# Quarter matmuls, GpSimd additions and shared statistics in the x1 stage of a four-layer convolution kernel

### What does this kernel compute?

```
def _gn(v, G=8):            # normalise over pairs of channels and all pixels
    g = v.reshape(B, G, 2, H, W)
    return ((g - mean(g)) / sqrt(var(g) + 1e-5)).reshape(v.shape)

# layer 0: a 1x1 convolution over 16 channels, leaky ReLU, scaled by its own range
y = einsum('bchw,oc->bohw', _gn(x), W2) + b
y = where(y >= 0, y, 0.1 * y)
x1 = x + (y - min(y)) / (max(y) - min(y) + 1e-8)      # min, max per image and channel
# layer 1: 2-D real FFT of _gn(x1), a 3x3 complex convolution of the spectrum, inverse FFT, added to x1
# layers 2 and 3: two 3x3 convolutions (the first on an 8-bit grid), each added to its input
```

### Which lines change?

- In both passes each mixing matmul becomes quarter matmuls of 64 contraction rows by 64 outputs. The zero quarters are left out. In the first pass two tiles are mixed together, the second one with its two halves exchanged, and one VectorE reduction covers both tiles.
- The row sums of tile j-8 are issued behind the mixing of tile j, also as two quarter matmuls, in the other two quarters of the array. Their weights are a constant, loaded once, and GpSimd no longer builds them.
- For three tiles of four, ScalarE writes the ReLU part to SBUF and GpSimd adds it to X; VectorE adds the fourth, and no longer sums while it adds. The constant k0 is no longer added to the tiles; it enters through the statistics and the edge row.
- The statistics of x1: squares on ScalarE for two tiles of four, `bn_stats` on VectorE for the other two, one group of four behind. The sum comes from the row sums.
- Behind the stage ScalarE copies the row sums out of PSUM, a small matmul (`join`) joins the two halves of the row sums, and one more small matmul carries the mean.

```diff
@@ gpsimd @@
-                    def sum_weights(b, j, k, first):
-                        if not first:
-                            pool.wait_ge(sum_done, b * J + j - 1)
-                        nc.gpsimd.tensor_tensor(sumw[:, k, 0:3], chanmask..., trig..., ALU.mult).then_inc(sumw_ready, 1)
+                    def add_relu(b, j, k):
+                        pool.wait_ge(leaky_done, b * J + j + 1)
+                        nc.gpsimd.tensor_tensor(Xf[:, j], Xf[:, j], rl[:, k], ALU.add).then_inc(added_pool, 1)
...
+                        with pool.Fori(0, J // 4) as g:
+                            for k in BY_POOL:                      # BY_POOL = {0: 1, 1: 2, 3: 3}
+                                add_relu(b, g * 4 + k, k)
@@ scalar @@
+                    def leaky(b, g, k):
+                        dst = pM[:, k] if k == 2 else rl[:, k]
+                        if k != 2:
+                            act.wait_ge(added_pool, b * (J // 4 * 3) + g * 3 - 3 + BY_POOL[k] + 3)
+                        act.wait_ge(lin_done, b * J + g * 4 + k + 1)
+                        nc.scalar.activation(dst, pM[:, k], ACT.Relu, bias=relu_b[:, :], scale=relu_s[:, :]).then_inc(leaky_done, 1)
+                    def squares(b, g, k):
+                        act.wait_ge(added_pool, b * (J // 4 * 3) + g * 3 + BY_POOL[k] + 3)
+                        act.wait_ge(sq_done, b * (J // 4 * 2) + g * 2 + k + 1)
+                        nc.scalar.activation(unused[:, k], Xf[:, g * 4 + k], ACT.Square, bias=shift[:, :],
+                                             accum_out=sq1[:, k, bass.ds(g, 1)]).then_inc(sq_done, 1)
...
+                        with act.Fori(1, J // 4) as g:
+                            for k in range(4):
+                                leaky(b, g, k)
+                            for k in range(2):
+                                squares(b, g - 1, k)
...
+                        act.wait_ge(sum_done, b * J + J)
+                        nc.scalar.activation(es[:, :], pE[:, :], ACT.Identity, accum_out=rows[:, 0:1]).then_inc(rows_ready, 1)
                         act.wait_ge(norm1_ready, b + 1)
+                        act.wait_ge(edge_done, b + 1)
@@ tensor @@
+                    def quarter(dst, left, j, r, c, start, stop):
+                        return nc.tensor.matmul(dst[c * HP:(c + 1) * HP], left, Xf[r * HP:(r + 1) * HP, j], start=start, stop=stop)
+                    def mixing(r):
+                        return mix0s[r * HP:(r + 1) * HP, r * HP:(r + 1) * HP]
+                    def mix_pair(b, i):
+                        wait_alone(pe, y_free, b * (J // 2) + i + 1, passed)
+                        for t in range(2):
+                            for r in range(2):
+                                m = quarter(pM[:, 2 * (i % 2) + t], mixing(r), 2 * i + t, r, r ^ t, True, True)
+                        m.then_inc(y_done, 1)
+                    def mix(b, j):
+                        k = j % 4
+                        if j < 4:
+                            wait_alone(pe, y_free, (b + 1) * (J // 2) + 2, passed)
+                        elif k == 2:
+                            wait_alone(pe, added_dve, b * (J // 4) + j // 4, passed)
                         else:
+                            wait_alone(pe, leaky_done, b * J + j - 3, passed)
+                        for r in range(2):
+                            m = quarter(pM[:, k], mixing(r), j, r, r, True, True)
+                        m.then_inc(y_done, 1)
+                    def row_sums(b, j):
+                        ...
+                        for r in range(2):
+                            m = quarter(pE[:, :], sumw[r * HP:(r + 1) * HP, j], j, r, 1 - r, j == 0, j == J - 1)
+                        m.then_inc(sum_done, 1)
...
-                        with pe.Fori(1, J // 4) as g:
-                            for k in range(4):
-                                mix(b, 1, g * 4 + k, k)
-                                row_sums(b, g * 4 + k - 2, k % 2, False, False)
+                        for j in range(J):
+                            mix(b, j)
+                            if j >= 8:
+                                row_sums(b, j - 8)
+                        for j in range(J - 8, J):
+                            row_sums(b, j)
+                        pe.wait_ge(rows_ready, b + 1)
+                        nc.tensor.matmul(pT[:, :], join[:, :], es[:, :], start=True, stop=True).then_inc(edge_done, 1)
@@ vector @@
-                    def x1_tile(b, j, k):
-                        dve.wait_ge(leaky_done, b * J + j + 1)
-                        nc.vector.scalar_tensor_tensor(out=Xf[:, j], in0=pM[:, k], scalar=k0[:, :], in1=Xf[:, j],
-                                                       op0=ALU.add, op1=ALU.add,
-                                                       accum_out=sum1[:, bass.ds(j, 1)]).then_inc(x1_done, 1)
+                    def x1_tile(b, g):
+                        dve.wait_ge(leaky_done, b * J + g * 4 + 3)
+                        nc.vector.tensor_tensor(Xf[:, g * 4 + 2], pM[:, 2], Xf[:, g * 4 + 2], ALU.add).then_inc(added_dve, 1)
+                    def x1_moments(b, g):
+                        dve.wait_ge(added_dve, b * (J // 4) + g + 1)
+                        nc.vector.bn_stats(stats_1[:, g, 0], Xf[:, g * 4 + 2])
+                        dve.wait_ge(added_pool, b * (J // 4 * 3) + g * 3 + 3 + 3)
+                        nc.vector.bn_stats(stats_1[:, g, 1], Xf[:, g * 4 + 3]).then_inc(bn_done, 1)
...
-                            for k in range(4):
-                                j = g * 4 + k
-                                dve.wait_ge(y_done, b * 2 * J + j + 1)
-                                nc.vector.tensor_reduce(tmax[:, bass.ds(j, 1)], pM[:, k], AX, ALU.max)
-                                nc.vector.tensor_reduce(tmin[:, bass.ds(j, 1)], pM[:, k], AX, ALU.min).then_inc(y_free, 1)
+                            for k in range(2):
+                                i = g * 2 + k
+                                pair = pM[:, 2 * k:2 * k + 2].rearrange("p a w -> p (a w)")
+                                dve.wait_ge(y_done, b * Y_IMAGE + i + 1)
+                                nc.vector.tensor_reduce(tmax[:, bass.ds(i, 1)], pair, AX, ALU.max)
+                                nc.vector.tensor_reduce(tmin[:, bass.ds(i, 1)], pair, AX, ALU.min).then_inc(y_free, 1)
...
                         with dve.Fori(1, J // 4) as g:
                             for k in range(4):
-                                x1_linear(b, g * 4 + k, k)
-                                x1_tile(b, g * 4 + k - 1, (k - 1) % 4)
+                                x1_linear(b, g, k)
+                            x1_moments(b, g - 1)
+                            x1_tile(b, g)
```

More of the change, by code:

```diff
@@ L62, in tables @@
     t["bandmask"] = (s1[:, None] == np.arange(BANDS)[None, :]).astype(np.float32)
-    t["chanmask"] = (c1[:, None] == np.arange(C)[None, :]).astype(np.float32)
     phi = 2 * np.pi * (J * s1[:, None] + np.arange(J)[None, :]) / H
     t["trig"] = np.stack([np.ones_like(phi), np.cos(phi), np.sin(phi)], -1).astype(np.float32)
+    sums = np.zeros((P, J, HB, C), np.float32)
+    sums[p, :, 0:3, c1] = t["trig"]
+    t["sumw"] = sums.reshape(P, J, HP)
+    slot = s1 % HB
+    t["gmean_dc"] = ((slot[:, None] == 0) & (c1[:, None] // 2 == c1[None, :] // 2)) * np.float32(0.5)
+    source = np.array([0, 1, 2, -1, 0, -1, -1, -1])[s1]
+    t["join"] = ((slot[:, None] == source[None, :]) & (c1[:, None] == c1[None, :])).astype(np.float32)
+    t["one_slot"] = (np.isin(s1, [0, 1]) * np.float32(-H * R_SCALE))[:, None]
     def fwd(k, length):
@@ L178, in program @@
             bandmask = sb("bandmask", [P, BANDS], f32, p1)
-            chanmask = sb("chanmask", [P, C], f32, p1)
+            sumw = sb("sumw", [P, J, HP], f32, p1)
+            gmean_dc = sb("gmean_dc", [P, P], f32, p1)
+            join = sb("join", [P, P], f32, p1)
+            one_slot = sb("one_slot", [P, 1], f32, p1)
             mix0 = sb("mix0", [P, P], f32, p1)
@@ L229, in program @@
                     ("ident", ident), ("gmean1", gmean1), ("trig", trig), ("bandmask", bandmask),
-                    ("chanmask", chanmask), ("fwd_even", fwd_even), ("fwd_odd", fwd_odd), ("inv_even", inv_even),
+                    ("sumw", sumw), ("gmean_dc", gmean_dc), ("join", join), ("one_slot", one_slot), ("fwd_even", fwd_even), ("fwd_odd", fwd_odd), ("inv_even", inv_even),
                     ("inv_odd", inv_odd), ("hi_slot", hi_slot), ("lo_slot", lo_slot),
@@ L379, in program @@
                 stats_x = sb("stats_x", [P, J, 6], f32, pm)
-                sum1 = sb("sum1", [P, J], f32, pm)
-                sq1 = sb("sq1", [P, J], f32, pm)
+                sq1 = sb("sq1", [P, 2, J // 4], f32, pm)
+                stats_1 = sb("stats_1", [P, J // 4, 2, 6], f32, pm)
+                part = sb("part", [P, 2], f32, pm)
+                rows = sb("rows", [P, 2], f32, pm)
+                shift = sb("shift", [P, 1], f32, pm)
```

(159 more changed lines are left out.)

19 lines of the change are left out of this document (3 added, 16 removed).

### Where does the old version spend its time?

One profiled execution on the slowest core, in us unless ns is written; L12 is line 12 of the kernel. 1 busy time (PEld: TensorE's weight loads), 2 busy tenths in 40 slices (PEclk: granted clock), 3 DMA queues, 4 the chain that ended last, 5 costly groups with the idle time before them and its releaser, 6 DMA issues. The chain is left out here.

```text
span 7405.1 us, 211170 instructions
## 1 busy us (share of the span) xinstructions
PE 6477.8 (87%) x67014; PEld 4060.7 (55%) x67014; DVE 5358.5 (72%) x10827; ACT 4247.0 (57%) x7744; POOL 1946.3 (26%) x3723
## 2 busy tenths in 40 slices
PE   0499899979989989997998999799688998898899
PEld 0158638836854873783586388268433433343344
DVE  7867786786777778677677777767776766676674
ACT  0076455626526553662653555266587887787776
POOL 2124304403421440441243144034211111111111
PEclk9999999989999999998999999899899999999999
DMA  5115404512530540351154045025456766676675
GB/s 168 44 29 145 123 0 118 145 34 63 145 90 9 143 137 8 97 146 55 40 145 113 0 128 145 24 71 146 93 141 173 203 179 170 172 205 165 170 192 126
DMA packets 504178, 833.17 MB, mean 113 GB/s; under 512 B 120090, under 2 KB 124314, under 8 KB 501914
## 3 DMA queue, kind: packets, MB, share of 16 engines
q1 hardware_dynamic: 440858, 696.45, 35.6%
q10 hardware_dynamic: 63104, 134.23, 5.8%
HBM read 441.13 MB, written 287.60 MB: 98 GB/s over the span
## 5 line engine op out<-in xcount | busy, mean ns | idle before, releaser
L1389 PE MATMUL pC<-xs,taps 128*128 128x512 f16 x4608 | 1093.9, 383 | 108.3 <-DMA xhalo<-xs 102.9
L678 PE MATMUL pM<-X,mix0s 128*128 (+1 forms) x2048 | 1116.2, 635 | 32.3
L743 PE MATMUL pM<-gw,xh 64*128 64x256 f16 (+1 forms) x24960 | 1121.2, 244 | 0.0
L743 PEld LDWEIGHTS pM<-gw,xh 64*128 64x128 f16 x24960 | 965.4, 95 | 122.3 <-issue 1.7
L1389 PEld LDWEIGHTS pC<-xs,taps 128*128 128x128 f16 x4608 | 448.7, 98 | 671.9 <-DVE xs L1438 90.0
L546 POOL TENSOR_TENSOR X<-X,zo 128x256 f32 (+1 forms) x512 | 371.6, 726 | 1592.7 <-DVE X L859 1592.7
L678 PEld LDWEIGHTS pM<-X,mix0s 128*128 128x128 f32 x2048 | 365.6, 196 | 686.8 <-issue 683.7
L859 DVE SCALAR_TENSOR_TENSOR X<-pZ,X 128x512 f32 (+1 forms) x512 | 354.1, 692 | 464.8 <-ACT zo L599 464.8
L629 ACT ACTIVATE yt<-pM 128x512 f16<-128x512 f32 x520 | 310.4, 597 | 620.4 <-PE pM L751 620.4
L572 ACT ACT_TABLE_LOAD x8 | 10.3, 1283 | 1142.8 <-DVEq L952 1142.8
L1305 ACT ACTIVATE scaled<-X,qbias,qscale 128x512 f32 (+1 forms) x512 | 410.9, 804 | 330.4 <-DMA X<-after_layer 279.3
(11 more groups left out here) (200 smaller groups left out, 13835.3 us busy)
## 6 DMA issues: line engine op xcount, KB each, us to landing
gw<-row_weights SPq DMA_DIRECT2D x520, 288.0 KB, 2.7
after_layer<-X SPq DMA_DIRECT2D x512, 256.0 KB
out_dram<-result SPq DMA_DIRECT2D x512, 256.0 KB
X<-in_x_dram SPq DMA_DIRECT2D x448, 256.0 KB
X<-after_layer ACTq DMA_DIRECT2D x224, 512.0 KB, 5.7
xhalo<-xs SPq DMA_DIRECT2D x504, 96.4 KB, 3.7
qhalo<-q SPq DMA_DIRECT2D x496, 96.2 KB, 4.0
row_weights<-gbuf SPq DMA_DIRECT2D x32, 576.0 KB, 3.8
```

The costliest lines, as they stand in the source:

```text
L678: nc.tensor.matmul(pM[:, k], mix0s[:, :], Xf[:, j], start=True, stop=True).then_inc(y_done, 1)
L743: nc.tensor.matmul(pY[:, r, col:col + nd * P], row(xh, r)[:, k, p, ri, off:off + P], weights(r, q_, d, nd, ri), start=ri == 0 and off == 1 ...
L1389: nc.tensor.matmul(bank, taps3[:, d, wh], xs[:, h, own, d:d + W], start=d == 0 and n == 0, stop=False)
```

### What were the times without the change?

| | before |
|---|---|
| time, median of 3 runs | 7402.4 us (7398.47 to 7406.33) |
| the profiled execution's own time | 7406.89 us |
| its span in the profile | 7405.1 us |
| TensorE busy | 6477.8 us, 87% |
| VectorE busy | 5358.5 us, 72% |
| ScalarE busy | 4247.0 us, 57% |
| GpSimd busy | 1946.3 us, 26% |
| granted TensorE clock, mean | 0.959 of full speed |

### What did the forecast say?

With quarters overlapping well, the prediction took the engines other than TensorE to bound the x1 stage, 78 us an image. Stage, first pass and tail gave 8 x (-39 - 4 + 6) = -296 us, so 7110 us, range 7030 to 7400 us.

### Did it help?

Change in run time: -4.1%.

The changed kernel takes 7101.72 us (median of 4 runs, 7098.59 to 7113.84), against 7404.36 us before (median of 4 runs): a ratio of 0.9591, 95% interval 0.9576 to 0.9605. The profiled execution has a span of 7096.8 us, 308 us less than before.

What follows compares the result with a forecast made beforehand.

Steps and rivals of the forecast that it cites:

- the other engines: x1 stage: if quarters overlap well, GpSimd, ScalarE and VectorE set the pace, 4.9 us a group, 39 us less an image.
- GpSimd's three additions: x1 stage: GpSimd adds three tiles of four, at twice the 743 ns of a 256-column addition, 4.5 us a group.
- The first pass: First pass of each image: half as many reductions, counted as 4 us less an image.
- The longer tail: End of the x1 stage: eight tiles of row sums, the copy and the join add some 6 us an image.
- The sum: Whole kernel, eight images: 8 x (-39 - 4 + 6) = -296 us.
- the good overlap: x1 stage: quarters in different parts of the array overlap well, so other engines set the pace, 78 us a stage.
- its rival: x1 stage: each quarter overlaps one pass of its neighbour, 1.71 us a tile, about 7385 us; nearly as likely.
- the other side: x1 stage: passes follow one another; little overlap ends near 8200 us, one-pass overlap about 7385 us; slower 0.18, same 0.14.

### Why was the prediction right?

**Main cause.** Before, TensorE set the pace of the x1 stage: it mixed a tile and summed the rows of another, 1.82 us a tile. With quarter matmuls in four different quarters of the array both run at the same time, in 0.86 to 0.88 us a tile; VectorE then sets the pace with 1.19 us a tile. The stage fell from 120.1 to 84.1 us an image, and the kernel from 7404.36 to 7101.72 us (ratio 0.9591, interval 0.9576 to 0.9605). That it is the running side by side, and not smaller matmuls or less elementwise work, was shown by one index: with the row sums placed in the mixing's own quarters, and all else as in the changed kernel, a tile took 1.71 us, the stage 113.3 us and the kernel 7324.97 us.

**Point by point.**

- The prediction let the other engines set the pace, at 4.9 us for four tiles. Measured: 4.77 us, VectorE without a gap (four linear parts in 2.99 us, then 0.60, 0.59 and 0.59 us). The size was in part luck: for VectorE alone the prediction had seven operations of at most 751 ns, which make 5.3 us (it wrote 5.2), and it took 4.9 us without a reason; with 5.3 us its sum would have given about 7150 us. The price came from durations, and three of the seven operations start closer together than that, 0.59 to 0.60 us apart where they last 0.67 to 0.68 us.
- GpSimd's three additions were priced at 4.5 us, from additions half as wide; three took 3.74 us. It is idle for 1.05 us in a group of 4.77 us, so it did not set the pace.
- The first pass was to gain 4 us an image and gained 4.4 us: half as many reductions, each twice as wide, with VectorE still setting the pace there.
- The longer tail was to cost 6 us. The stretch from VectorE's last addition to the next root grew from 3.1 to 7.35 us, layer 1 by 0.6 us and the stretch from its statistics to the next image by 0.5 us: 5.4 us together. The last eight tiles of row sums run alone at 0.86 us a tile and end 4.3 us behind VectorE's last addition, and ScalarE's copy of the sums waits for them. VectorE's own statistics of the stage end only 0.6 us before the sums, so faster sums alone would not win all of this back.
- The sum, 296 us less in all, was measured as 303 us less. The range, 7030 to 7400 us, took in the good overlap and its rival alike, so that the time lies in it does not tell them apart; the next point does.
- The step that missed was the weight given to the other side: "nearly as likely" that the two passes of a float32 matmul leave each quarter overlapping only one pass of its neighbour, 1.71 us a tile and no gain. In the trace four passes, one in each quarter, start within 0.03 us of each other, and the next set 0.42 us later. The two passes of one quarter do follow each other, but all quarters go through them together. The weight also stood against the prediction's own chances, 0.68 for a faster kernel and 0.14 for the same time. And the time that it gave for that case, about 7385 us, does not follow from its terms: 0.11 us less in each of 64 tiles and 4 us less in the first pass, against 6 us more in the tail, make 5 us an image and about 7362 us. Whether the passes already stand interleaved in the instruction stream, or TensorE draws them together, stays open. The Trainium skill, "TensorEngine Tiling (Array Packing)", section "Tiling Modes", states that different tiles of the array can load weights and multiply in parallel; by that rule the good overlap was to be expected, and the trace agrees, with four starts in 0.03 us.

**Both parts were needed for the whole gain.** The x1 stage with each part alone, in us an image (before: 120.1):

| | elementwise work as before | divided anew |
|---|---|---|
| whole matmuls, one form | 120.1 (the kernel before) | 113.5 |
| quarters, mixing and sums side by side | 95.2 | 84.1 (the kernel after) |

With whole matmuls and the new division TensorE still takes 1.72 us a tile, and only the short waits between its matmuls go (1.82 us a tile before). With quarters alone the pace falls to 1.37 us a tile, at which ScalarE and VectorE are both full; the new division takes the tile down to 1.19 us. (The kernel with quarters and the old division also lacks VectorE's running sum and has constant weights for the row sums, so its cell is not exactly the old elementwise work.)

### What carries over to other kernels?

Where a matmul's weights are block diagonal, look for a second matmul over the same kind of data that can use the empty quarters: here the pair cost 0.86 to 0.88 us instead of 1.72 us, in float32. Find first which engine is next in line: here quarters with the old division gave some two thirds of the stage's gain, and the rest came from dividing the elementwise work so that VectorE had no gap, ScalarE 0.26 us and GpSimd 1.05 us of idle time in 4.77 us. Price the next engine by starts, not by durations.

### What did the runs show of the hardware that was not expected?

- Alternating a matmul of 128 rows by 128 outputs with one of 128 rows by 64 outputs cost time by itself: 1.06 and 1.00 us where each takes 0.86 us when both are 128 by 128. That made a kernel with whole matmuls in the x1 stage and less elementwise work on VectorE slower than the one before (7453.65 against 7409.11 us), and with both at one form it took 7328.18 us. The narrow matmul is not slow in itself: with no mixing between them, nine with 64 outputs took 4.51 us in the tail of the stage, neighbours writing different halves of the outputs, and nine with 128 outputs 7.89 us. The Trainium skill, "TensorEngine Tiling (Array Packing)", section "Tiling Modes", states that a change of the tiling mode drains TensorE; the trace agrees, with 0.14 to 0.20 us more at each change here.
- Two quarters that write different partitions of one PSUM bank run side by side without loss: the same pass of the mixing's two quarters lasts 0.62 to 0.65 us as a merged pair where one record lasts 0.59 us, so the two start within 0.06 us of each other, and together they take the 0.86 us of a whole matmul.
- In the first pass of the second image the mean granted clock was 0.94 of full speed before and 0.81 after, with TensorE busy 74.98 us of 85.60 before and 48.29 of 82.30 after (a stretch of the kernel before, then one of the kernel after: us, busy time of TensorE, its weight loads, VectorE, ScalarE and GpSimd, clock):

```profile
905.80:991.40 85.60, 74.98 (x137) 22.34 (x138) 80.45 (x150) 0.00 (x0) 1.01 (x3) 0.94 0.00 0
...
869.00:951.30 82.30, 48.29 (x268) 10.61 (x270) 76.94 (x89) 0.00 (x0) 0.55 (x1) 0.81 0.00 0
```

It cost next to nothing, since VectorE sets the pace there; the pairs of tiles here start 2.26 us apart whether the eight matmul records of a pair take 1.09 us, at a granted clock of 1.00 (2.4 GHz), or 1.99 us, at 0.50 (1.2 GHz):

```profile
880.47 1.09 PE L688 MATMUL pM<-X,mix0s 64*64 64x512 f32 x8 [1.17 <-DVE tmin L975]
882.73 1.99 PE L688 MATMUL pM<-X,mix0s 64*64 64x512 f32 x8 [1.17 <-DVE tmin L975]
884.99 1.99 PE L688 MATMUL pM<-X,mix0s 64*64 64x512 f32 x8 [0.28 <-DVE tmin L975]
```
